# Attention and ternary feed-forward on eight cores: a new order of VectorE's work beside the gate products, an earlier place for normalizing probabilities, and a later store of the token scales

### What does this kernel compute?

```python
xn = layernorm(x)                                  # x: (2, 4096, 2048)
# attention: 16 heads of 128, window of 2048 keys, causal
q, k, v = xn @ Wq, xn @ Wk, xn @ Wv
attn = softmax(where(mask, -inf, q k^T) / sqrt(128))
s = (attn v) @ Wo
# feed-forward, 8192 hidden, weights are signs
xq = round(clip(127/max|rms(xn)| * rms(xn))) / scale  # a scale for each token
h = silu(xq @ sign(W_g).T) * (xq @ sign(W_u).T)
g = silu(h @ sign(W_d).T)
out = x + s * g
```

### Which lines change?

Three things move. On VectorE beside the projections, `probabilities(j)` stands right behind the last eviction of tile j - 1 instead of ahead of `maximum(j + 1)`. Beside the gate products VectorE has a loop of its own: the normalization comes first, then the hidden half of the step before, then the context, the maximum, the first eviction of the transposed tile, the scaled gate, and the two other evictions; before, the hidden half n stood between the second and the third eviction of its own step, and the scaled gate ahead of the first eviction. TensorE's up products there are split 12 and 4 instead of 10 and 6 around the second part of the transposes. On SyncE the store of the token scales goes from behind the normalization to projection group 160; its value is read at group 216.

```diff
@@ beside_gate
-            steps += [("t", j - 1, 0), ("u", n, 0, 10), ("t", j - 1, 1), ("u", n, 10, 16), ("t", j - 1, 2)]
+            steps += [("t", j - 1, 0), ("u", n, 0, 12), ("t", j - 1, 1), ("u", n, 12, 16), ("t", j - 1, 2)]
@@ vector, beside the projections
                 elif step[0] == "s":
-                    if step[1] > 0:
-                        probabilities(step[1] - 1)
+                    if step[1] == 1:
+                        probabilities(0)
                     maximum(step[1])
                 elif step[0] == "t" and step[2] == 2:
                     evict_part(*step[1:])
+                    probabilities(step[1] + 1)
@@ vector, beside the gate products
-            for step in beside_gate():
-                if step[0] == "g" and step[3] == DC:
-                    ...  # scaled gate n
-                elif step[0] == "u" and step[3] == DC:
-                    ...  # hidden half n
-                elif step[0] == "s":
-                    probabilities(step[1] - 1)
-                    maximum(step[1])
-                elif step[0] == "last":
-                    probabilities(NQT - 1)
-                elif step[0] == "t":
-                    evict_part(*step[1:])
-                elif step[0] == "av":
-                    context(step[1])
+            for n in range(2 * OP):
+                j = 96 + n
+                if 1 <= n <= 32:
+                    probabilities(j - 1)
+                if n > 0:
+                    hidden_half(n - 1)
+                if n < 34 and n % 2 == 1:
+                    context((n + 93) // 2)
+                if n < 32:
+                    maximum(j)
+                if n <= 32:
+                    evict_part(j - 1, 0)
+                scaled_gate(n)
+                if n <= 32:
+                    evict_part(j - 1, 1)
+                    evict_part(j - 1, 2)
+            hidden_half(2 * OP - 1)
@@ sync
             store_xq(CT - 1)
-            e.wait_ge(s_sc, CT - OT0)
-            e.dma_start(out=d_c.rearrange("t p -> p t"), in_=scol[:],
-                        allow_slow_non_contiguous=True).then_inc(s_cst, 16)
 ...
+                    if u == 160:
+                        e.wait_ge(s_sc, CT - OT0)
+                        e.dma_start(out=d_c.rearrange("t p -> p t"), in_=scol[:],
+                                    allow_slow_non_contiguous=True).then_inc(s_cst, 16)
```

More of the change, by code:

```diff
@@ new lines, in scaled_gate, with hidden_half @@
+            def scaled_gate(n):
+                if n == 0:
+                    e.wait_ge(s_cb, 16)
+                e.wait_ge(s_g, n + 1)
+                e.tensor_tensor(SILB[n % 2], BANK[6], f32(CBC + (n % 2) * 1024, 512), ALU.mult).then_inc(s_gs, 1)
+            def hidden_half(n):
+                hc, qb = divmod(n, 2)
+                c0 = h_col(hc) + qb * 512
+                e.wait_ge(s_silu, n + 1)
+                e.wait_ge(s_u, n + 1)
+                e.tensor_tensor(AR[:, c0:c0 + 512], BANK[7], SILB[n % 2], ALU.mult).then_inc(s_gate, 1)
@@ L839, in _ @@
+            hidden_half(2 * OP - 1)
+            sums_of_tokens()
+            for n in range(32):
+                if n == 24:
+                    sums_of_weights(0, 0)
+                e.wait_ge(s_o, n + 1)
+                if n >= 8:
+                    e.wait_ge(s_sst[n % 8], 16 * (n // 8))
+                e.tensor_copy(f32(so_col(n % 8), 512), BANK[n % 8]).then_inc(s_oe, 1)
             for q in range(NP):
```

### Where does the old version spend its time?

One profiled execution on the slowest core, in us unless ns is written; L12 is line 12 of the kernel. 1 busy time (PEld: TensorE's weight loads), 2 busy tenths in 40 slices (PEclk: granted clock), 3 DMA queues, 4 the chain that ended last, 5 costly groups with the idle time before them and its releaser, 6 DMA issues.

```text
span 2712.4 us, 39229 instructions; the slowest of 8 cores (2702.9 to 2712.4 us)
## 1 busy us (share of the span) xinstructions
PE 2552.5 (94%) x14368; PEld 1279.2 (47%) x14368; DVE 1277.9 (47%) x2114; ACT 1201.4 (44%) x1127; POOL 367.7 (14%) x448
## 2 busy tenths in 40 slices
PE   4899799999999999998888899999999999999998
PEld 2444355555555555544444444444444444444443
DVE  3364255555555555555555531476666761001011
ACT  4566244444444444555655610345545443233231
POOL 0000000000000000000000000255554452000000
PEclk9999899999999999999999999999999999999999
DMA  7655613322330324522332267755565658877581
GB/s 187 171 156 123 142 55 81 88 64 83 87 86 28 105 65 107 144 72 51 76 76 51 38 139 139 141 93 92 111 114 105 116 101 183 194 159 133 115 168 44
DMA packets 113947, 290.46 MB, mean 107 GB/s; under 512 B 10848, under 2 KB 52320, under 8 KB 109024
## 3 DMA queue, kind: packets, MB, share of 16 engines
q0 software_dynamic: 37568, 163.60, 32.9%
q1 hardware_dynamic: 72736, 99.18, 12.0%
q10 hardware_dynamic: 3456, 25.17, 3.0%
HBM read 358.68 MB, written 63.44 MB: 156 GB/s over the span
## 4 chain that ended last, share of the span: by engine, by line
PE 80%; issue 7%; DVE 5%; ACT 4%; DMA 3%; SPq 1%; DVEq 0%; ACTq 0%; POOL 0%; POOLq 0%
PE sc L526 12%; PE pa L380 12%; PE sc L601 10%; PE pa L377 9%; PE pa L526 5%; PE pav L450 4%; PE pa L601 4%; PE pav L407 4%; PE sc L400 3%; PE sc L380 3%; PE sc L504 3%; DVE sc L711 2%; PE pav L526 2%; PE sc L377 2%; PE pav L601 2%
## 5 line engine op out<-in xcount | busy, mean ns | idle before, releaser
L990 ACT ACTIVATE AR<-AR 128x2048 f16<-128x2048 bf16 (+1 forms) x192 | 360.0, 1906 | 289.9 <-DMA AR<-wd 197.9
L983 ACT COPY AR<-pav 128x1024 bf16<-128x1024 bf16 x190 | 192.3, 1012 | 459.8 <-PE pav L407 459.8
L380 PE MATMUL pa<-AR 128*128 128x512 bf16 x1536 | 367.7, 380 | 8.8 <-ACT AR L921 8.8
L526 PE MATMUL sc<-AR 128*128 128x512 f16 x1552 | 341.3, 379 | 1.2 <-DVE AR L837 1.2
L711 DVE CUSTOM_DVE_ANT_0 sc<-sc,MASK 128x1920 f32<-128x1920 f32 x128 | 277.0, 2164 | 107.8 <-PE sc L400 107.6
L601 PE MATMUL sc<-AR 128*128 128x512 bf16 x1280 | 286.7, 379 | 0.0
L377 PE MATMUL pa<-AR 128*128 128x512 bf16 x1152 | 274.5, 379 | 0.0
L974 ACT ACTIVATE AR<-sc,smx 128x2176 bf16<-128x2176 f32 x128 | 266.1, 2079 | 5.6 <-DVE smx L714 5.2
L526 PEld LDWEIGHTS sc<-AR 128*128 128x128 f16 x1552 | 151.7, 98 | 184.7 <-issue 1.7
L407 PE MATMUL pav<-IDN,AR 128*128 128x128 bf16 x2368 | 199.4, 219 | 36.3 <-DVE AR L702 17.3
L407 PEld LDWEIGHTS pav<-IDN,AR 128*128 128x128 bf16 x2368 | 154.9, 98 | 130.2 <-issue 77.4
(11 more groups left out here) (119 smaller groups left out, 2931.8 us busy)
## 6 DMA issues: line engine op xcount, KB each, us to landing
AR<-wg POOLq DMA_DIRECT2D x64, 512.0 KB, 5.3
AR<-wu POOLq DMA_DIRECT2D x64, 512.0 KB, 5.9
AR<-wd POOLq DMA_DIRECT2D x64, 512.0 KB, 6.7
AR<-x_tm ACTq DMA_DIRECT2D x16, 1024.0 KB, 6.7
d_v<-AR SPq DMA_DIRECT2D x24, 512.0 KB, 2.9
d_k<-AR SPq DMA_DIRECT2D x24, 512.0 KB, 5.4
AR<-d_k POOLq DMA_DIRECT2D x16, 768.0 KB, 6.0
AR<-d_v POOLq DMA_DIRECT2D x16, 768.0 KB, 7.8
```

What stands on the lines that cost most here:

```text
L380: mm = e.matmul(bank, AR[:, w0 + sub * 128:w0 + (sub + 1) * 128], tokens(0, b if kind == "k" else 4 + b, k), start=(k == 0), stop=(k == DC ...
L526: mm = e.matmul(BANK[m % 8], f16(w0 + k * 128, 128), a[:, k], start=(k == 0), stop=(k == 7))
L983: e.copy(AR[:, c0 + r0 * 128:c0 + r1 * 128], PT[:, 0:(r1 - r0) * 128]).then_inc(s_pt, 1)
L990: e.sign(out, AR[:, w0:w0 + 2048]).then_inc(s_sign, 1)
```

### How long did it take before?

| what | value |
|---|---|
| measured time, median of 3 | 2712.31 us |
| profiled execution: its own time / its span | 2713.97 us / 2712.4 us |
| span of the cores | 2702.9 to 2712.4 us |
| TensorE busy | 2552.5 us, 94% |
| VectorE, ScalarE busy | 1277.9 us (47%), 1201.4 us (44%) |
| chain that ended last, TensorE's share | 80%, issue 7%, VectorE 5%, ScalarE 4%, DMA 3% |
| 400 to 1200 us (tiles beside projections): TensorE, VectorE, ScalarE busy of 800.0 | 783.65, 457.19, 373.98 us |
| 1260 to 1560 us (tiles beside gate products): TensorE, VectorE, ScalarE busy of 300.0 | 253.56, 162.01, 178.89 us, granted clock 1.00 |
| 27 starts of the masked maximum (L711) beside the gate products | 1239.3 to 1549.9 us |
| first scores' wait for the load of the queries (240 to 400 us) | 5.3 us, once |
| store of the scales (d_c from scol), 4 KB / load of MASK, 1056 KB, behind it: to landing | 32.9 us / 33.7 us |

### What was expected?

TensorE was taken to bound the kernel, losing time in waits for VectorE; 52 us beside the gate products, 13 from the normalization and 3 from the store sum to 68 us, giving 2644 us, range 2628 to 2665.

### Faster or slower?

Run time went down by 3.3%.

The changed kernel takes 2620.8 us (median of 4, 2620.4 to 2624.48) against 2712.31 us of the kernel before, a ratio of 0.9666 with a 95% interval of 0.9647 to 0.9685: 92 us less, where 68 were forecast.

A forecast was written before the change was run, and what follows sets the result against it.

The forecast's parts named there:

- I count 3 us: Before the first scores: with the store of scales moved, 3 us gained of the 5.3 us wait for the queries.
- The gate stage, forecast at 52 us: Beside the gate products: waits of 53.3 us, plus 3.9 us in the first two pairs, go, less 5 us new wait.
- 20.4 were forecast: Beside the gate products: TensorE alone, without 3.5 us of waits, needs about 20.4 us a pair of steps.
- the new wait of 5 us: Beside the gate products: four up products instead of six between second and third part cost 0.15 us a step.
- two waits of TensorE, for the first and for the third eviction: Beside the gate products: 1.1 us behind maximum and scaled gate, 2.4 us behind the hidden half; both should go.
- The new loop: Beside the gate products: VectorE and ScalarE need 9.3 us a step, 18.5 a pair, below TensorE's need.
- The normalization beside the projections, forecast at 13 us: Beside the projections: 23 waits of 0.7 us for the normalization, 15.2 us, go nearly whole, giving 13 us.
- One premise: Beside the projections: the exponentials are usually done when the previous tile's last part is evicted.
- was taken as free: Store of the scales at group 160: may hold up later stores, but these have most of a block's time.

### Why was the prediction too cautious?

Its direction and its main cause were right, its size was 24 us short: 68 us forecast, 92 measured. The step that failed most is "I count 3 us", for the store of the token scales; that store alone was worth 15.7 us.

**The main cause of the outcome** is the order of VectorE's work beside the gate products, alone 61.7 us of the 92 (2653.06 against 2714.75 us). Before, the hidden half, which waits for a SiLU, stood ahead of the eviction of the last transposed part, and so ahead of the value products, the normalization and the next maximum, whose exponential the next SiLU waits for in turn. With that one line put back, the kernel loses 67 us (2684.55 against 2617.9 us) and is back at 24.3 us a pair of tiles (24.1 before, 20.3 after). The eviction that passes the scaled gate and the new split of the up products give nothing: with both undone the kernel takes 2618.14 us, and the stage is some 2 us shorter.

**The gate stage, forecast at 52 us, gave 61.8.** Taking the named waits as the gain worked, since TensorE without them is the next bound, at 20.3 us a pair where 20.4 were forecast: 58.3 us of waits for VectorE in the whole stage (39.9 + 16.4 + 2.0) became 0.9. The term that was mis-sized was the new wait of 5 us that the split of four products was to bring; it did not appear. The rest is 5.1 us less busy time of TensorE for the same 2307 products, 382.9 against 377.8 us. The granted clock, 0.91 for 1200 to 1240 us before, is now 1.00 throughout, which makes an estimated 3.6 us of it. The forecast had no term for it.

**The reading of why the stage was slow was half right.** It took two waits of TensorE, for the first and for the third eviction, as two costs with two cures. Only the second cure was needed. The period was that of a loop through VectorE, ScalarE and the value products, and the 1.1 us wait was spare time within it: it vanished with the hidden half put back too, while the other wait grew from 2.4 to 3.1 us a time and the pair stayed at 24 us.

**The new loop was judged rightly** as below TensorE's need: maximum to next maximum is 9.23 us after in the step that the loop sets, 9.3 were forecast. It has little to spare: in half of the steps the maximum starts right behind the hidden half.

**The normalization beside the projections, forecast at 13 us, gave 16.6** (alone: 2698.19 against 2714.75 us; the same stage on the single cores says 17 to 18). The named waits were 15.2 us; taking off 2 us for some that might remain was the error, as none did, and 2 to 3 us beyond them went too, without a cause that a row names. One premise was wrong and did no harm: the exponentials are not done when the last part of the tile before is evicted. On core 1 of the changed kernel VectorE waits for them 94 times, 1.1 us each; but it has the time, and TensorE does not wait for it there.

**The store of the scales, forecast at 3 us, gave 15.7** (put back alone: 2633.61 against 2617.9 us, give or take 7). The forecast looked at one wait, 5.3 us for the load of the queries, and took part of it. The 8.8 us wait just ahead, of a projection group for an eviction by ScalarE, was not tied to the store, since it names ScalarE; but that engine waited 19.6 us for a spill's buffer, and the spill was held in SyncE's queue (issues of 9.27 and 10.44 us behind 4 KB of scales, 0.64 and 0.37 without). Both waits fell, 14.1 us to 0.9, and with them a stretch of 14 us at a granted clock of 0.55. The Trainium skill says in "DMA: Bandwidth & Descriptors", section "Rules for kernel authors", that a non-contiguous last dimension "Lowers to one descriptor per element"; by that rule I estimate 1024 descriptors of 4 bytes for the store, one for each token. The trace agrees: in the 6 us in which most of the moved store runs (816 to 822 us, core 3) the DMA engines take 1056 packets under 512 bytes, and beside a spill without the store (840 to 848 us) 16. Before, the 4 KB took 32.9 us to land, more than the median store of 512 KB of any kind (2.9 to 9.7 us).

**At its new place, projection group 160, the store was taken as free, and was not everywhere.** In the profiled execution two cores take 4.4 and 7.2 us longer beside the projections than the other six, and are the slowest, with 2622.3 and 2622.9 us against at most 2616.3. On core 3 VectorE stands still for 6.7 us some 11 us behind the store, TensorE waits 4.1 us for it, and its granted clock is then 0.50 for 834 to 838 us. Four kernels with the store there show such a gap on five of 32 cores, four without it on none of 32. As the metric is the slowest core, this part of the gain was given back in that execution. Why VectorE stands still is open: the products that it waits for had ended.

The three parts measured by themselves, 61.7 + 16.6 + 15.7 = 94.0 us, add up to the 92 of the whole well within their intervals of 4 to 7 us each. They stand in different stages, so none hides another.

### What carries over to other kernels?

In an in-order engine, put an instruction that waits for a long chain behind every one that others wait for and that is ready; here one such place was worth 62 us. Where two waits of the bottleneck engine lie in one period, write down the loop through the other engines first: a wait that is not on the loop is spare time and no gain. A wait that names a copy may be a buffer that waits for a DMA, so look at the issues of the queue, and keep stores of single elements away from stretches in which others need that queue.

### What did the runs show of the hardware?

An issue of a DMA can itself take long: behind a store of 1024 single elements SyncE spent 9.27, 10.44 and, in another run, 16.89 us on issues that take 0.3 to 0.7 us without it. The same store landed after 20.2 and 12.4 us on two cores in the middle of the projections, and there the next issue of SyncE, 12 us or more later, took 0.33 us. Small elements are not the only way to this: late in the kernel before, nine loads of the hidden blocks in a row kept SyncE for 33.55 us (2268.69 us, core 1).

TensorE's clock cost more than its waits show. Around waits of 8.8 and 5.3 us the granted clock of 14 us was 0.55. With the hidden half put back, 16 value products took 3.38 us after a wait of 3.29 us, at a granted clock of 0.51 for 3.2 us, and 1.91 us after another wait of 3.29 us: the same wait did not always lower the clock.

A switch between exponential and SiLU cost the 1.28 us of the table load and nothing visible beside it: the load that starts at 1307.16 us is followed by its SiLU at 1308.45. The Trainium skill, "ScalarE: Activation LUTs", section "What ACT_TABLE_LOAD costs", gives 1283 ns for the load, which the trace shows too (1.28 us), and a drain of 1380 ns more, for which this timeline has no room: the instruction before ends at 1307.14 us.
